# The 64 sure tiles of the expert stage written out, VectorE's operations interleaved, and the transposed activations copied by ScalarE

**Profile.** One profiled execution on the slowest core, in us unless ns is written; L12 is line 12 of the kernel. 1 busy time (PEld: TensorE's weight loads), 2 busy tenths in 40 slices (PEclk: granted clock), 3 DMA queues, 4 the chain that ended last, 5 costly groups with the idle time before them and its releaser, 6 DMA issues.

```text
span 924.5 us, 19322 instructions
## 1 busy us (share of the span) xinstructions
PE 853.2 (92%) x5753; PEld 390.6 (42%) x5754; DVE 668.3 (72%) x2287; ACT 665.8 (72%) x1044; POOL 223.1 (24%) x297
## 2 busy tenths in 40 slices
PE   3699999999999999999999999999999659999993
PEld 1223434343444343434434343434333336666662
DVE  8455968686776869596968687786845448898883
ACT  1498888889898989798888889898989214444440
POOL 2000121221303031212121221303021224455553
PEclk9599999999999999999999999999999769999997
DMA  3995010100102010101010110101010733455540
GB/s 103 328 303 176 2 54 6 48 31 23 54 1 54 1 53 1 53 1 54 2 54 9 45 35 19 54 1 48 1 47 1 228 96 108 131 143 138 137 137 26
DMA packets 42097, 64.87 MB, mean 70 GB/s; under 512 B 5038, under 2 KB 31815, under 8 KB 42000
## 3 DMA queue, kind: packets, MB, share of 16 engines
q1 hardware_dynamic: 35168, 46.32, 18.2%
q0 software_dynamic: 6656, 16.93, 5.1%
q10 hardware_dynamic: 176, 0.40, 0.1%
HBM read 40.11 MB, written 24.56 MB: 70 GB/s over the span
## 4 chain that ended last, share of the span: by engine, by line
PE 75%; DVE 15%; issue 5%; ACT 2%; DMA 2%; SPq 1%; POOL 0%; DVEq 0%; POOLq 0%; ACTq 0%
PE pv L1255 21%; PE sc L1244 13%; PE sc L1432 8%; PE ps_a L1189 5%; DVE stack L752 4%; PE ps_c L1328 3%; PE pv L1263 3%; PE ps_a L1205 3%; PE ps_a L1319 2%; PE ps_a L1320 2%; PE ps_c L1289 2%; PE pv L1439 2%; PE ps_c L1448 2%; PE ps_a L1448 2%; DVE ffn_t L878 2%
## 5 line engine op out<-in xcount | busy, mean ns | idle before, releaser
L545 ACT ACTIVATE arena<-sc 128x1024 f32<-128x1024 f32 x512 | 511.5, 1036 | 97.8 <-PE sc L1244 97.8
L1255 PE MATMUL pv<-arena,vx 128*16 128x512 f32 x2048 | 271.8, 603 | 0.3 <-ACT arena L545 0.2
L1244 PE MATMUL sc<-arena 32*128 32x512 f16 x1024 | 182.7, 387 | 5.4 <-ACT arena L545 3.6
L1244 PEld LDWEIGHTS sc<-arena 32*128 32x128 f16 x1024 | 45.6, 91 | 220.4 <-issue 127.6
L516 POOL DMA_INDIRECT out<-o_tok,m_id x80 | 78.6, 982 | 85.1 <-DVE o_tok L1122 57.2
L1432 PE MATMUL sc<-wgu,qk_sq 128*128 x160 | 88.5, 636 | 0.2 <-DVE qk L1106 0.2
L488 POOL DMA_INDIRECT expert_rows<-rows,place_i x64 | 63.9, 999 | 76.3 <-DVE rows L890 51.3
L627 ACT ACTIVATE qk<-sc 128x256 f32<-128x256 f32 x80 | 30.7, 383 | 61.7 <-PE sc L1432 48.3
L706 DVE TENSOR_TENSOR qk<-ps_a,wn_all 128x256 f32<-128x256 f32 x61 | 25.7, 422 | 60.9 <-ACT qk_sq L550 60.9
L1255 PEld LDWEIGHTS pv<-arena,vx 128*16 128x16 f32 x2048 | 33.5, 94 | 59.4 <-issue 38.2
L472 POOL TENSOR_SCALAR score<-score 128x4 f32<-128x4 f32 x16 | 5.2, 325 | 221.0 <-ACT score L574 221.0
(11 more groups left out here) (239 smaller groups left out, 1392.5 us busy)
## 6 DMA issues: line engine op xcount, KB each, us to landing
stack<-expert_rows SPq DMA_DIRECT2D x51, 194.0 KB, 2.4
expert_rows<-tmp_c SPq DMA_DIRECT2D x2, 3104.0 KB, 25.1
mod_c<-mod_rows SPq DMA_DIRECT2D x16, 256.0 KB
wgu<-in_L_ffn_routed_gate_w SPq DMA_DIRECT2D x1, 4096.0 KB, 23.8
wgu<-in_L_ffn_routed_up_w SPq DMA_DIRECT2D x1, 4096.0 KB, 35.0
hT<-expert_rows SPq DMA_DIRECT2D x10, 194.0 KB
h_a<-expert_rows SPq DMA_DIRECT2D x10, 194.0 KB, 2.4
vx<-expert_rows SPq DMA_DIRECT2D x10, 194.0 KB
```

The costliest lines, as they stand in the source:

```text
L545: nc.scalar.activation(probs[s % NP], sc[s % 2][:, :], ACT.Exp, scale=c_reg).then_inc(exp_done, 1)
L1244: last = te.matmul(sc[s % 2][:, n * N:(n + 1) * N], qks[p][q, 1, g, t * 128:(t + 1) * 128], qks[p][q, 0, g, :], start=True, stop=True)
L1255: last = te.matmul(pv[g % 2][32 * j:32 * j + 16, :], vx[p][:, t, g * HG + j, :], probs[(2 * u + j // 2) % NP][:, j % 2 * N:(j % 2 + 1) * N ...
```

**Old kernel.**

- median of 3 runs: 924.12 us (922.61 to 924.13)
- the profiled execution: 926.26 us, span 924.5 us
- mean granted TensorE clock over the span: 0.966
- expert stage, in the trace: from about 760 to 916 us
- busy in 820 to 840 us of it: TensorE 19.98, VectorE 18.17, ScalarE 9.32, GpSimd 10.56 of 20 us, clock 1.00
- VectorE, mean of one: activation (L1102, L1106), `hT` copy (L1112), times gate (L1119), plus residual (L1122): 415, 421, 422, 280, 292 ns
- ScalarE, mean of one: `xT` copy (L622), tanh of 256 columns (L627), token ids (L637): 265, 383, 287 ns
- GpSimd, mean of one output scatter (L516): 982 ns

**Task.**

```python
x = x + ga * attention(layernorm(x) * (1 + ca) + sa)      # x: [16, 512, 128], ca, sa, ga, ... from c
h = layernorm(x) * (1 + cb) + sb                          # 8192 tokens of 128
logits = h @ gate_w                                       # 32 experts
topk_ids, scores = argmax(logits), sigmoid(max(logits))
xs = h * scores[:, None]
order = argsort(topk_ids); sorted_x = xs[order]
g = ragged_dot(sorted_x, routed_gate_w, tokens_per_expert)   # 128 -> 256
u = ragged_dot(sorted_x, routed_up_w, tokens_per_expert)     # 128 -> 256
d = ragged_dot(silu(g) * u, routed_down_w, tokens_per_expert) # 256 -> 128
x = x + gb * (swiglu(h, shared_gate_w, shared_up_w, shared_down_w) + d[inverse(order)])
```

**Patch.** Tiles 0 to 63 (`SURE = TOKENS // 128`) are written out on all five engines, with constant counts and addresses; the loop begins at round 8. The copy of `hT` (128x256, PSUM to SBUF) is ScalarE's, after the tanh and before the token ids of each tile. On VectorE the two operations that depend on each other (first and second half of the activation; times gate and plus residual) no longer stand next to each other: the order is activation 1, times gate, activation 2, plus residual.

```diff
@@ -287,6 +287,7 @@
         START_BANKS = (ps_a[:, :], ps_c[:, :], sc[1][:, 0:N], sc[1][:, N:])
         FFN_BANKS = (sc[0][:, 0:N], sc[0][:, N:], sc[1][:, 0:N], sc[1][:, N:])
         AHEAD = 3
+        SURE = TOKENS // 128
         TABLE_STEPS = 16
 
         block = ctx.enter_context(nc.Block())
@@ -325,7 +326,7 @@
 
         def later_rounds(eng, last_round, tile):
 
-            with eng.Fori(1, ROUNDS) as i:
+            with eng.Fori(SURE // R, ROUNDS) as i:
                 with eng.If(last_round >= i):
                     for r in range(R):
                         tile(Step(r, R, i), r)
@@ -407,8 +408,8 @@
                 need(sp, m_y_sb, t.at(1, 1 - R))
                 sp.dma_start(mx[r], rows_dram[bass.ds(at, 128), :]).then_inc(m_in[r], 16)
 
-            for r in range(R):
-                load_tile(Step(r), r, first_rows[r] if r < AHEAD else None)
+            for n in range(SURE):
+                load_tile(Step(n), n % R, first_rows[n] if n < AHEAD else None)
             last_round = load_last_round(sp)
             later_rounds(sp, last_round, load_tile)
             load_tile(Step(R, R, last_round), 0)
@@ -517,8 +518,8 @@
                                       m_y[r % RY], None, bounds_check=TOKENS - 1, oob_is_err=False)\
                     .then_inc(m_out[r % RY], 16)
 
-            for r in range(R):
-                scatter_tile(Step(r), r)
+            for n in range(SURE):
+                scatter_tile(Step(n), n % R)
             last_round = load_last_round(pool)
             later_rounds(pool, last_round, scatter_tile)
             for r in range(RY):
@@ -634,17 +635,28 @@
                     act.wait_ge(t_skip, 6)
                 alone(act)
                 k = slice(t.add, t.add + 1) if t.reg is None else bass.ds(t.at(1, 0), 1)
-                nc.scalar.activation(m_id[r][:, :], mx[r][:, ROW_ID:ROW_ID + 1].bitcast(I32), ACT.Identity, bias=skipped[:, k])                    .then_inc(m_id_ready, 1)
-
-            def tile(t, r):
+                nc.scalar.activation(m_id[r][:, :], mx[r][:, ROW_ID:ROW_ID + 1].bitcast(I32), ACT.Identity, bias=skipped[:, k])\
+                    .then_inc(m_id_ready, 1)
+
+            def m_copy_hT(t, r):
+                act.wait_ge(m_hT_ps, t.at(1, 1))
+                need(act, m_y_ps, t.at(1, -1))
+                nc.scalar.copy(m_hT[r % 2][:, :], pv[1][:, 0:I]).then_inc(m_hT_sb, 1)
+
+            def tile(t, r, first=False):
                 m_copy_xT(t.plus(1), (r + 1) % R)
                 m_gate_tanh(t, r)
+                if not (first and r < 2):
+                    m_copy_hT(t.plus(-2), (r - 2) % R)
                 m_copy_id(t, r)
 
             m_copy_xT(Step(0), 0)
-            for r in range(R):
-                tile(Step(r), r)
-            later_rounds(act, load_last_round(act), tile)
+            for n in range(SURE):
+                tile(Step(n), n % R, first=n < R)
+            last_round = load_last_round(act)
+            later_rounds(act, last_round, tile)
+            for n in (2, 1):
+                m_copy_hT(Step(R - n, R, last_round), -n % R)
 
 
         @block.vector
@@ -1097,41 +1109,39 @@
             v.tensor_scalar(skipped[:, :], skipped[:, :], float(TOKENS), None, ALU.mult).then_inc(t_skip, 1)
 
 
-            def m_activate(t, r):
+            def m_activate(t, r, between=None):
                 dve.wait_ge(m_tanh, t.at(1, 1))
                 v.scalar_tensor_tensor(m_t[r % 2][:, :], m_t[r % 2][:, :], 1.0, sc[r % 2][:, 0:I], ALU.add, ALU.mult)\
                     .then_inc(m_act, 1)
+                if between is not None:
+                    m_gated(*between)
                 dve.wait_ge(m_act, t.at(2, 1))
                 need(dve, m_hT_ps, t.at(1, -1))
                 v.scalar_tensor_tensor(m_h[r % 2][:, :], m_t[r % 2][:, :], 0.5, sc[r % 2][:, I:2 * I], ALU.mult, ALU.mult)\
                     .then_inc(m_act, 1)
 
-            def m_copy_hT(t, r):
-                dve.wait_ge(m_hT_ps, t.at(1, 1))
-                need(dve, m_y_ps, t.at(1, -1))
-                v.tensor_copy(m_hT[r % 2][:, :], pv[1][:, 0:I]).then_inc(m_hT_sb, 1)
-
-            def m_scale(t, r):
+            def m_gated(t, r):
 
                 dve.wait_ge(m_y_ps, t.at(1, 1))
                 if t.reg is not None or t.add >= RY:
                     dve.wait_ge(m_out[r % RY], out_count(t))
                 v.tensor_tensor(m_y[r % RY], m_y_bank[r % 2][:, 0:D], mx[r][:, ROW_GATE:ROW_GATE + D], ALU.mult)\
                     .then_inc(m_y_mul, 1)
+
+            def m_residual(t, r):
+
                 dve.wait_ge(m_y_mul, t.at(1, 1))
                 v.tensor_tensor(m_y[r % RY], m_y[r % RY], mx[r][:, ROW_Z:ROW_Z + D], ALU.add).then_inc(m_y_sb, 1)
 
             def tile(t, r, first=False):
 
+                old = None if first and r < 4 else (t.plus(-4), (r - 4) % R)
                 if not (first and r < 1):
-                    m_activate(t.plus(-1), (r - 1) % R)
-                if not (first and r < 2):
-                    m_copy_hT(t.plus(-2), (r - 2) % R)
-                if not (first and r < 4):
-                    m_scale(t.plus(-4), (r - 4) % R)
-
-            for r in range(R):
-                tile(Step(r), r, first=True)
+                    m_activate(t.plus(-1), (r - 1) % R, old)
+                if old is not None:
+                    m_residual(*old)
+            for n in range(SURE):
+                tile(Step(n), n % R, first=n < R)
             last_round = load_last_round(dve)
             later_rounds(dve, last_round, tile)
 
@@ -1139,12 +1149,13 @@
 
                 return Step(R - n, R, last_round), -n % R
 
-            m_activate(*last(1))
+            m_activate(*last(1), last(4))
+            m_residual(*last(4))
+            m_gated(*last(3))
+            m_residual(*last(3))
             for n in (2, 1):
-                m_copy_hT(*last(n))
-                m_scale(*last(n + 2))
-            for n in (2, 1):
-                m_scale(*last(n))
+                m_gated(*last(n))
+                m_residual(*last(n))
 
 
         @block.tensor
```

**After the run.** The kernel now needs 1.6% less time.

| | before | after |
|---|---|---|
| median | 924.08 us (920.92 to 925.8, 6 runs) | 908.37 us (905.5 to 910.04, 6 runs) |
| the profiled execution, span | 926.26 us, 924.5 us | 910.04 us, 908.2 us |
| scatter of tile 0 to scatter of tile 64 | 118.22 us | 107.32 us |
| scatter of tile 64 to scatter of tile 79 | 28.56 us | 25.15 us |

The ratio is 0.9835, with a 95% interval from 0.9817 to 0.9852. The spans differ by 16.3 us. Of that, 10.9 us lie in the 64 written-out tiles and 3.4 us in the 16 that are still looped; the first scatter came 2.0 us earlier (766.70 instead of 768.69). The tail behind the last scatter is the same (9.03 us in both). One execution's stage may begin some us earlier or later than another's whatever the kernel: in the profiles of this study the first scatter lies anywhere from 762.70 to 768.69 us.

The account below looks back on a forecast made before the run. The prediction took TensorE at about 1.66 us a tile as the remaining bound, GpSimd close behind. From 924.1 us it took 12.0 (written-out tiles) and 1.0 (looped), added 2.0 (slips): about 913 us, 8 in 10 between 907 and 920.

Parts of the forecast that it names:

- Two engines set the pace together, VectorE needs 1.65 us: Expert stage before: TensorE (1.66 us a tile unwaited) and VectorE (1.65) feed each other and slip, making 1.85 us.
- the slips that would stay: Expert stage after the change: late loads and instructions not there in time, 2.0 us added back to the time.
- Each round adds the branch, writing out removes it: Expert-stage loop: a tile at a turn takes 1.86 us instead of 1.66; writing out removes seven turns.
- Interleaving should save a little more: VectorE's order: moving the copy takes off 0.34 us, interleaving a little more, leaving at most 1.31 us a tile.
- TensorE is left at 1.66 us a tile: 64 written-out tiles: TensorE remains at about 1.66 us each, 106.2 us instead of 118.2, 12.0 us less.
- The looped tiles gain perhaps 1 us: The 16 tiles still looped: the freed VectorE saves perhaps 1 us there.
- ScalarE has room for the copy: ScalarE with the hT copy (estimated 0.38 us): about 1.32 us a tile, under TensorE's 1.66 us.
- The way to 931 us: Rival: ScalarE's waits or code fetching delay TensorE 0.3 us a tile, 1.96 us each; slower overall was given 0.09.
- The sum: Whole kernel: 924.1 - 12.0 - 1.0 + 2.0 = 913.1 us, from written-out tiles, looped tiles and remaining slips.

**Why the prediction was right in its number and wrong in its cause.**

**The main cause.** The kernel became faster, 924.08 to 908.37 us, because the loads of the expert rows no longer come just in time. Before, VectorE added the residual of tile t-4 behind the `hT` copy of tile t-2, which itself waits for TensorE's transposes (12 waits, 3.6 us in all, between 775 and 870 us); only then was the row buffer free and its next load issued, 2.67 us ahead of its use, with a load that takes 2.4 us to land. So TensorE and the loads held each other: the rows are wanted three tiles behind the one whose transposes the copy takes, and in the trace these three took 5.32 us (819.93 to 825.25), where three without a wait take 4.91 us. The change takes that copy out of the way, and the loads go out 3.59 us ahead. With the whole change in place and only the residual held back until the copy is done, the kernel took 925.07 us. With the kernel before and only the two operations exchanged, it took 913.86 us.

**"Two engines set the pace together, VectorE needs 1.65 us" (wrong).** This is the step that failed. The figure itself holds: five operations back to back take 1.64 to 1.65 us. What failed is the cost put on it, that two chains of nearly the same length lose at every slip and so make 1.85 us of 1.66. With all five still on VectorE, the order exchanged and the tiles written out, VectorE worked with hardly a pause, TensorE's tiles took 1.635 us but for a few slips, and the kernel took 910.03 us. And with four operations and idle time on VectorE, but a late residual, it took 925.07 us. Where the loads go out early, VectorE's amount of work costs almost nothing; what cost the time was the place of the residual in its order. The prediction named late loads only among the slips that would stay, at 2 us for these and all others.

**"Each round adds the branch, writing out removes it" (a term of its own, and small).** With the tiles only written out the kernel took 923.13 us, a ratio of 1.0003 with an interval of 0.2% on either side. The loads were still late, and of the saved turns only 2.0 us were left in the 64 tiles. On top of early loads they count for more: about 0.65 us for a turn, and 110.91 us against 107.32 us for 64 tiles with the changed kernel looped and written out. The prediction read a turn as one tile of 1.86 us; the tile ahead of that one is long too (2.09 us in the trace of before, from 815.98 to 818.07).

**"Interleaving should save a little more" (hardly).** The written-out kernel with the order exchanged, but the copy on VectorE and nothing interleaved, takes 107.82 us for 64 tiles and 26.09 us for the looped ones, the changed one 107.32 and 25.15 us, so 1.4 of the 14.3 us at most are theirs by the traces. What the copy's move and the interleaving are worth one by one was not tried.

**"TensorE is left at 1.66 us a tile" (right, a little less).** 1.635 us. Sixty-four of those are 104.6 us; measured were 107.32 us, so 2.7 us are slips, most of them behind a few program fetches and at the entry of the loop. Predicted were 106.2 us and 2 us of slips.

**"The looped tiles gain perhaps 1 us" (too small).** From tile 64 to tile 79 it went from 28.56 to 25.15 us, 3.4 us. The late loads were there as well: with only the two operations exchanged, and VectorE's work unchanged, these tiles took 26.51 us.

**"ScalarE has room for the copy" (right).** The copy takes 0.37 us there (estimated were 0.38), ScalarE is 12.5 of 20 us busy, and in 95 us in the middle of the stage TensorE's weight loads wait 0.2 us for the copy, once. The way to 931 us, ScalarE or program fetches delaying every tile by 0.3 us, did not come about: slips that came about 3 us behind fetches cost 0.3 to 0.6 us at three places in after (784 to 786, 801 to 803 and 834 to 836 us).

**The sum.** Predicted were -12.0 and +2.0 for the 64 tiles and -1.0 for the looped ones, -11.0 us, to 913 us. Measured were -10.9 and -3.4 us, 14.3 us in the traces, and 15.7 us by the medians. So of the 4.7 us that were missed, 2.4 are the looped tiles, 0.9 the written-out ones, and 1.4 the difference between these two executions' stages and the medians. The number came near because any cause that ended in "TensorE doesn't wait" gives the same sum; the direction and the size are no evidence of the cause.

**Program fetches.** The Trainium skill, "Runtime: NRT & Kernel Launch", section "Instruction fetch mechanics", says that a taken branch can force a fetch, which is one reason why kernels prefer full unrolling, and that crossing a block of 16 KiB is mostly hidden. In these traces a turn costs about 0.65 us, so looping does cost time here, but not by a fetch: the kernel before has none between 787 and 866 us, with five turns in that stretch. Written out alone brought 1.0003, with five slips of up to about 1 us, each about 3 us behind a fetch of 0.02 MB. With loads 3.59 us ahead, such fetches were followed by slips of 0.3 to 0.6 us at three places and by none at two (814 and 846 us). That the room of the loads is what hides them is likely from this and was not tried by itself.

**What to carry to other kernels.**

Before an engine's busy time is taken for the bound, follow one buffer round its circle: last read, load issued, rows wanted. Where issue to use is about the load's landing time, the order of the last reader within its engine's list is the lever, and a two-line exchange can be worth more than moved work or a written-out loop (here the exchange alone took the kernel from 924 to 913.86 us, and writing out alone to 923.13 us). And writing out this loop paid only once the tiles no longer waited for loads.

**What the runs showed of the hardware.**

A wait of TensorE costs more than its length. The timeline of after, TensorE and its weight loads (PEld), over a tile that came in time and one that came late:

```profile
799.33 0.27 PE L1429 MATMUL pv<-ident,stack 128*128 128x128 f32 x1
799.33 0.30 PEld L1443 LDWEIGHTS sc<-wgu,qk_sq 128*128 128x128 f32 x2
...
799.43 1.02 PE L1443 MATMUL sc<-wgu,qk_sq 128*128 x2
...
800.30 0.38 PE L1450 MATMUL pv<-ident,qk 128*128 128x128 f32 x2
...
801.07 0.33 PE L1429 MATMUL pv<-ident,stack 128*128 128x128 f32 x1
...
801.27 0.30 PEld L1443 LDWEIGHTS sc<-wgu,qk_sq 128*128 128x128 f32 x2
...
801.27 1.12 PE L1443 MATMUL sc<-wgu,qk_sq 128*128 x2
...
802.23 0.38 PE L1450 MATMUL pv<-ident,qk 128*128 128x128 f32 x2
```

In the first tile the weights of the gate and up product (L1443) are loaded at 799.33, 0.10 us ahead of its first matmul at 799.43, which starts 0.10 us behind the transpose; the next transposes follow 0.87 us later. In the tile that came late, load and matmul both start at 801.27, 0.20 us behind the transpose, and the next transposes are 0.96 us behind. From this transpose to the next one it is 1.83 us instead of 1.64, although no idle time is shown in it. The Trainium skill, "TensorE: Matmul & The Clock Gate", section "Architectural detail: the array is 16× 32×32, not 1× 128×128", says that TensorE can pull a weight load ahead of matmuls in flight. The rows agree: the load lies ahead of its matmul in the first tile, and in the late one it does not. That the missing head start is the reason for the 0.2 us is inferred. It fits the many tiles of the kernel before that took 1.82 to 1.86 us while the profile shows TensorE only 1.5 us of waits ahead of these transposes in 95 us: a load that lands a moment late would cost about 0.2 us on top.

The second is that GpSimd's scatter is no floor at 1.64 us: its starts are 1.63 to 1.64 us apart in after, with 0.65 us of "issue" between, but 1.28 to 1.30 us where scatters had piled up (849.55, 850.85, 852.13).
